# Softmax sums spread by 32 columns of ones in four strips of one bank, and the q and output projections trading places in PSUM

## What was changed

The product with ones makes the sums with 32 columns of ones instead of 64: each column half of each head goes into a strip of 32 partitions of its own, and all four strips lie in one PSUM bank. The copy of the sums is 512 wide instead of 1024, and four transfers instead of two bring them to `sum_t`. q of the next pair is projected into the second ring slot instead of `side`, and the output projection goes to `late` (banks 4 and 5) instead of that ring slot. The waits follow: the first maxima tile waits for q_high instead of q_low, the second one waits for the addition to y_tok, the first score waits for q_low, and q's projection waits for the previous pair's exponentials.

```diff
+SUM_ROWS = ((slice(0, 32), slice(32, 64)), (slice(64, 96), slice(96, 128)))
...
-        row_sum = sb("row_sum", [128, S], F32)
+        row_sum = sb("row_sum", [128, GROUP], F32)
...
-        RING_USERS = ["K", "O", "V", "S0", "S1", "S2", "S3", "S4", "S5", "S6", "S7", "S8", "SPREAD", "S9", "S10", "S11",
+        RING_USERS = ["K", "Q", "V", "S0", "S1", "S2", "S3", "S4", "S5", "S6", "S7", "S8", "SPREAD", "S9", "S10", "S11",
                       "S12", "S13", "S14", "S15"]
...
-                for h in range(2):
-                    sp.dma_start(sum_t[:, h, :], row_sum[64 * h:64 * h + 1, :].rearrange("a (p t) -> a p t", p=128))\
-                      .then_inc(sum_t_here, 16)
+                for c in range(2):
+                    for h in range(2):
+                        row = SUM_ROWS[c][h].start
+                        sp.dma_start(sum_t[ROWS[c], h, :], row_sum[row:row + 1, :].rearrange("a (p t) -> a p t", p=64))\
+                          .then_inc(sum_t_here, 16)
...
-                act.activation(row_sum[:, :], src, ACT.Copy).then_inc(sum_kept, 1)
+                act.activation(row_sum[:, :], src[:, 0:GROUP], ACT.Copy).then_inc(sum_kept, 1)
...
-                elif before == "O":
-                    pe.wait_ge(y_added, r.times(1, 1))
+                elif before == "Q":
+                    pe.wait_ge(q_low, n.times(1, 1))
...
             def max_tiles(n, m, first=False):
                 if m == 0 and not first:
-                    pe.wait_ge(q_low, n.times(1, 1))
+                    pe.wait_ge(q_high, n.times(1, 1))
...
+                if m == 1 and not first and n.number >= 3:
+                    pe.wait_ge(y_added, n.times(1, -2))
...
             def weigh(p, step, first, last):
+                if kt == 0 and c == 0 and last:
+                    pe.wait_ge(y_added, p.times(1, -1))
...
             def spread_sum(q, dst):
-                for c in range(2):
-                    for part in (1, 0):
+                for part in (1, 0):
+                    for c in range(2):
                         for h in range(2):
-                            mm = pe.matmul(dst[ROWS[h], c * 512:(c + 1) * 512], ones[:, 0:64],
-                                           sum_split[:, part, c, h, :], start=part == 1, stop=part == 0)
+                            mm = pe.matmul(dst[SUM_ROWS[c][h], 0:GROUP], ones[:, 0:32], sum_split[:, part, c, h, :],
+                                           start=part == 1, stop=part == 0)
...
             def pair(p, behind, last):
                     project(w_slot[n.parity], x_slot, 1, ring_of("K"), k_proj)
-                    project_q(n)
+                    ring_free(p, "Q", absent)
+                    project(w_slot[n.parity], x_slot, 0, ring_of("Q"), q_proj)
                 if behind == 2:
-                    ring_free(p, "O", absent)
-                    project_o(r, ring_of("O"))
+                    pe.wait_ge(o_kept, p.times(2))
+                    pe.wait_ge(row_max, n.times(MAXJ))
+                    project_o(r, late)
```

More of the change, by code:

```diff
@@ L541, in split_x, with keep_q @@
                 act.activation(x_split[:, b, 0, :], x_ps[b], ACT.Copy).then_inc(x_high, 1)
-            def keep_q(n):
+            def keep_q(n, src):
                 act.wait_ge(q_proj, n.times(1, 1))
-                act.activation(q_hi[n.parity][:, :], side, ACT.Copy, scale=Q_SCALE).then_inc(q_high, 1)
+                act.activation(q_hi[n.parity][:, :], src, ACT.Copy, scale=Q_SCALE).then_inc(q_high, 1)
             def keep_k(n, src, first=False):
@@ L601, in keep_sum @@
                 if not first:
-                    act.wait_ge(sum_t_here, q.times(32))
-                act.activation(row_sum[:, :], src, ACT.Copy).then_inc(sum_kept, 1)
+                    act.wait_ge(sum_t_here, q.times(64))
+                act.activation(row_sum[:, :], src[:, 0:GROUP], ACT.Copy).then_inc(sum_kept, 1)
             start = Pair(act, 0, 0)
@@ L609, in _ @@
             split_w(2)
-            keep_q(start)
+            keep_q(start, side)
             split_x(1)
@@ L629, in pair @@
                     keep_k(n, ring_of("K"), first)
-                    keep_q(n)
+                    keep_q(n, ring_of("Q"))
                     keep_v(n, ring_of("V"), first)
@@ L753, in ring_free @@
                     pe.wait_ge(sum_kept, q.times(1, 1))
-                elif before == "O":
-                    pe.wait_ge(y_added, r.times(1, 1))
+                elif before == "Q":
+                    pe.wait_ge(q_low, n.times(1, 1))
                 else:
                     pe.wait_ge(exped, p.times(STEPS, int(before[1:]) + 1))
-            def project_q(n):
-                pe.wait_ge(row_max, n.times(MAXJ))
-                project(w_slot[n.parity], x_slot, 0, side, q_proj)
             def max_tiles(n, m, first=False):
@@ L876, in pair @@
                 n, q, r = p.step(1), p.step(-1), p.step(-2)
-                absent = (("K", "V") if last else ()) + (() if behind else ("SPREAD",)) + (() if behind == 2 else ("O",))
+                absent = (("K", "Q", "V") if last else ()) + (() if behind else ("SPREAD",))
                 if not last:
@@ L981, in split_x, with part_q @@
                 dve.tensor_tensor(x_split[:, b, 1, :], x_ps[b], x_split[:, b, 0, :], ALU.subtract).then_inc(x_low, 1)
-            def part_q(n):
+            def part_q(n, src):
                 dve.wait_ge(q_high, n.times(1, 1))
-                dve.scalar_tensor_tensor(out=q_lo[n.parity][:, :], in0=side, scalar=Q_SCALE, in1=q_hi[n.parity][:, :],
+                dve.scalar_tensor_tensor(out=q_lo[n.parity][:, :], in0=src, scalar=Q_SCALE, in1=q_hi[n.parity][:, :],
                                          op0=ALU.mult, op1=ALU.subtract).then_inc(q_low, 1)
@@ L1009, in invert @@
             def invert(q, first=False):
-                dve.wait_ge(sum_t_here, q.times(32, 32))
+                dve.wait_ge(sum_t_here, q.times(64, 64))
                 if not first:
@@ L1039, in _ @@
             split_w(2)
-            part_q(start)
+            part_q(start, side)
             split_x(1)
@@ L1053, in pair @@
                 part_k(n, ring_of("K"))
-                part_q(n)
+                part_q(n, ring_of("Q"))
                 if behind == 2:
-                    add_y(r, ring_of("O"))
+                    add_y(r, late)
                 for m in range(MAXJ):
```

## What the kernel has to compute

```python
q, k, v = (split_heads(x @ w) for w in (w_q, w_k, w_v))       # 16 heads of 64
attn = softmax(einsum('bnqd,bnkd->bnqk', q, k) / 8)
o = einsum('bnqk,bnkd->bnqd', attn, v)                        # heads joined again
y = o @ w_proj + b_proj + x
x = layernorm(x + layernorm(y) * ln_gamma + ln_beta)
h = silu(x @ wg.T) * (x @ wu.T)
return layernorm(x + h @ wd.T)
```

## Baseline

| | before |
|---|---|
| median time | 1388.55 us |
| profiled execution, own time | 1387.39 us |
| its span | 1385.5 us |
| TensorE (PE) busy | 1322.4 us, 95% |
| VectorE (DVE) busy | 1030.1 us, 74% |
| ScalarE (ACT) busy | 816.1 us, 59% |
| GpSimd (POOL) busy | 1200.8 us, 87% |
| mean granted TensorE clock | 0.985 of full |
| one pair, at 704.43 to 742.91 us | 38.48 us |

### One profiled run, no edit

The page is one execution under the profiler, slowest core; times in us unless marked ns, Lnnn a source line. Parts: engine busy times, 40 slices in busy tenths (PEclk is TensorE's granted clock), DMA queues, the critical chain, the costliest instruction groups (busy, mean ns, idle before and its releaser), DMA issues.

```text
span 1385.5 us, 23701 instructions
## 1 busy us (share of the span) xinstructions
PE 1322.4 (95%) x9481; PEld 574.9 (41%) x9481; DVE 1030.1 (74%) x1048; ACT 816.1 (59%) x911; POOL 1200.8 (87%) x566
## 2 busy tenths in 40 slices
PE   3799999999999999999999999999999999998786
PEld 2234434444444443444444444344444444432454
DVE  5767777777787777777778777777777877776774
ACT  3355566665566556666556655666655665556344
POOL 6299999999999999999999999999999999999563
PEclk9799999999999999999999999999999999999899
DMA  4000000000000000010000000010000000000011
GB/s 150 7 9 24 24 24 24 14 28 24 24 24 24 25 24 24 24 32 10 24 24 24 24 25 24 24 40 17 10 25 24 24 24 24 19 19 17 2 39 38
DMA packets 44013, 35.79 MB, mean 26 GB/s; under 512 B 21377, under 2 KB 38913, under 8 KB 43905
## 3 DMA queue, kind: packets, MB, share of 16 engines
q1 hardware_dynamic: 42096, 31.93, 8.2%
q10 hardware_dynamic: 1808, 2.36, 0.5%
HBM read 23.33 MB, written 2.36 MB: 19 GB/s over the span
## 4 chain that ended last, share of the span: by engine, by line
PE 79%; DVE 9%; POOL 6%; ACT 4%; issue 1%; DMA 1%; POOLq 0%; ACTq 0%; DVEq 0%; SPq 0%
PE ps L817 30%; PE ps L797 23%; PE ps L802 8%; PE ps L777 7%; PE ps L730 6%; POOL prob_sum L468 4%; DVE q_lo L986 3%; DVE y_tok L1033 3%; ACT q_hi L546 2%; PE ps L828 2%; DVE tile_max L997 1%; POOL rstd L490 1%; PE ps L920 1%; PE ps L929 1%; ACT x_split L656 1%
## 5 line engine op out<-in xcount | busy, mean ns | idle before, releaser
L468 POOL TENSOR_TENSOR prob_sum<-prob_sum,probs 128x1024 f32<-128x1024 f32 (+1 forms) x384 | 971.0, 2529 | 55.0 <-POOL prob_sum L468 0.5
L997 DVE TENSOR_REDUCE tile_max<-ps 128x2 f32<-128x1024 f32 x512 | 589.0, 1215 | 197.0 <-PE ps L777 193.3
L581 ACT ACTIVATE probs<-ps 128x1024 f32<-128x1024 f32 x512 | 523.5, 1024 | 52.8 <-PE ps L802 23.3
L817 PE MATMUL ps<-probs,v_slot 128*64 128x512 f32 x2048 | 455.2, 595 | 0.0
L817 PEld LDWEIGHTS ps<-probs,v_slot 128*64 128x64 f32 x2048 | 153.9, 137 | 263.0 <-issue 244.0
L777 PE MATMUL ps<-k_hi,q_hi 64*128 64x512 f16 x1024 | 197.1, 382 | 12.1 <-DVE tile_max L997 11.8
L468 POOL TENSOR_TENSOR prob_sum<-probs 128x1024 f32<-128x1024 f32 (+1 forms) x64 | 148.8, 2326 | 65.7 <-ACT probs L581 65.7
L588 ACT ACTIVATE o_raw<-ps 128x512 f32<-128x512 f32 x64 | 38.2, 598 | 280.1 <-PE ps L817 280.1
L797 PE MATMUL ps<-q_hi,k_hi 64*128 64x512 f16 x1024 | 194.8, 377 | 4.4 <-DVE y_tok L1033 1.3
L797 PE MATMUL ps<-q_hi,k_lo 64*128 64x512 f16 x1024 | 194.2, 376 | 0.0
L797 PE MATMUL ps<-q_lo,k_hi 64*128 64x512 f16 x1024 | 194.2, 376 | 0.0
(11 more groups left out here) (93 smaller groups left out, 948.8 us busy)
## 6 DMA issues: line engine op xcount, KB each, us to landing
row_inv<-inv_dram SPq DMA_DIRECT2D x64, 256.0 KB, 3.7
w_slot<-w_split SPq DMA_DIRECT2D x31, 192.0 KB, 2.2
x_tok<-in_L_attn_x_dram SPq DMA_DIRECT2D x4, 512.0 KB, 13.3
x_slot<-x_split SPq DMA_DIRECT2D x4, 512.0 KB, 3.0
wp_slot<-in_L_attn_w_proj_dram SPq DMA_DIRECT2D x32, 64.0 KB, 2.0
out_dram<-x_split SPq DMA_DIRECT2D x8, 256.0 KB, 2.3
m_tile<-max_rows SPq DMA_DIRECT2D x64, 2.0 KB
sum_t<-row_sum SPq DMA_DIRECT2D x64, 4.0 KB, 2.0
```

What stands on the lines that cost most here:

```text
L468: pool.tensor_tensor(tot, a, probs[:, kt, heads, :], ALU.add).then_inc(summed, 1)
L581: act.activation(probs[:, step % KT, :, :], ring_of(f"S{step}").rearrange("p (h n) -> p h n", h=2), ACT.Exp).then_inc(exped, 1)
L817: mm = pe.matmul(o_ps[ROWS[h], :], v_slot[p.parity][:, kt, ROWS[h]], probs[:, kt, h, :], start=kt == 0, stop=kt == KT - 1)
L997: dve.tensor_reduce(tile_max[:, m // 2::KT, m % 2], couple_of(m).rearrange("p (h n) -> p h n", h=2), AX_X, ALU.max).then_inc(row_max, 1)
```

## Measured

New time over old: 0.9884, so faster.

The changed kernel takes 1372.09 us (median of four runs, 1369.64 to 1372.33) against 1387.43 us for the kernel before in the same comparison: ratio 0.9884, 95% interval 0.9867 to 0.9902. That is 15.3 us less.

A forecast was written before the change was run, and what follows sets the result against it. TensorE was taken to bound the 31 pair steps: 31 times 0.4 (12.4 us) plus 31 times 0.1 (3.1 us), about 15 us off 1388.55, gives 1373.5, stated as 1374.5 us for stalls that move, range 1369 to 1383.

The forecast's parts named there:

- That the four strips run side by side: Sums: in four strips of 32 the eight matmuls need two slots, 0.43 us, instead of four slots, 0.86 us.
- The rival forecast: Sums: four strips don't overlap, eight matmuls take 1.7 us, each pair pays 0.86 us more; about 1412 us; slower given 0.05.
- 0.45 us, so 0.4 us less per pair: Sums: the eight matmuls take 0.45 us instead of 0.86, over 31 pairs 12.4 us less.
- The allowance of 0.02 us: Sums: some loss for loading four weights in one slot, so 0.45 us was forecast where two slots are 0.43.
- So only about 0.1 us is kept: Head of the step: of 0.23 us saved, VectorE's maxima at 1.22 us each leave about 0.1 per pair, 3.1 us in all.
- The first score's wait: Head of the step: TensorE stands still about 0.23 us until y_tok has been added; with q in the ring this falls away.
- That the two added transfers pass unnoticed: After the sums: transfers delay the inverse about 1.2 us, sums come 0.8 us earlier, and a tile maximum lets both pass.
- The sum: Whole kernel: 12.4 us from the sums and 3.1 us from the head, about 15 us less than 1388.55, so 1373.5.
- for stalls that move: Whole kernel: the reason given for saying 1374.5 us where the terms came to 1373.5.

## Review

### Why the prediction came out near the measured time, and which of its steps failed

The main cause of the 15.3 us is time taken off TensorE, which sets the pace of every pair of heads. The usual pair takes 37.93 us instead of 38.49. Of these 0.55 us, 0.32 come from the sums and 0.23 from the head of the pair. Each part was run alone: the sums in four strips alone took 1378.41 us (9.6 us less, ratio 0.994), the two projections in each other's places alone 1380.84 us (7.1 us less, ratio 0.995). The forecast was 1374.5 us and 1372.09 were measured, but two of its terms were mis-sized in opposite directions and a third was put at nothing, so part of that nearness is luck.

- **That the four strips run side by side** was right. With the eight matmuls issued twice a pair became 0.43 us longer, two slots of 0.215 us. The rival forecast, that they run singly and the kernel takes 1412 us, fell. The Trainium skill, page "TensorE: Matmul & The Clock Gate", in the part on packing small matmuls, has matmuls in distinct column groups run together, started about 4 ns apart. This trace agrees: the four strips of a slot start 3 to 4 ns apart.
- **"0.45 us, so 0.4 us less per pair"**, the forecast for the sums, was too large a gain, because a cost was looked for in the wrong place. The allowance of 0.02 us was for loading four weights in a slot, and that costs nothing that the runs show. What is paid is 0.10 us when TensorE goes from the 64-column tiles of the product with v to 32-column tiles. It stayed 0.10 us when the sums were issued twice, and it appeared in full when the old kernel was given 32 columns of ones in its old two halves: the pair became 0.10 us longer. By the Trainium skill, page "TensorEngine Tiling (Array Packing)", under Key Properties, changing the tiling mode drains TensorE; the trace agrees, with 0.10 us here.
- **"So only about 0.1 us is kept" at the head** was the step that missed most. The forecast was that VectorE, which begins its maxima at the same moment as before, would be late with the seventh of them and hold back the ninth maxima tile (the prediction calls it the ninth score tile). The whole 0.23 us arrived instead, with the projections alone as with the whole change. The bound rested on 1.22 us per maximum, which is the duration of a single one. What sets the pace is the distance of one from the next, 1.13 us. Seven maxima then take 8.0 us and not 8.5: in the changed kernel the seventh ended at 711.24 us, and the tile that needs it started at 711.44 without a wait.
- **The first score's wait** was read rightly: in the kernel before it waited for the addition to y_tok, and 0.23 us of idle TensorE vanished when that wait moved to the second maxima tile, which starts 0.7 us after the addition has ended.
- **That the two added transfers pass unnoticed** was wrong in part. The median case did hold: the last packet lands 3.63 us after the first issue, the reciprocal comes at 4.23. But two transfers had left 1.18 us of slack (2.63 and 3.81), four leave 0.60, and packets are late now and then. In the old kernel the latest landing, at 3.64 us, still fell inside the slack; in the changed one five of 27 pairs lost 2.7 us together in the profiled run. That is chance in part: when the sums were issued twice, also with four transfers, no pair was late. With two transfers that read two strips each, and all else as changed, no pair was longer in two runs, but that edit also took away 60 small packets in each pair, so the slack alone is not shown to be what cured it.
- **The sum** came near because these errors had opposite signs: 0.08 us per pair too much for the sums, 0.13 too little for the head, and 2.7 us of late transfers against 1 us set aside "for stalls that move". 31 times 0.55 is 17 us, and 17 less 2.7 is 14.4, against the 15.3 measured.

What stays open: with two transfers of two strips each the pairs saved 2.7 us, yet the kernel took 1371.99 and 1370.98 us in two comparisons, not measurably less than 1372.09. Both profiled runs had TensorE's clock at its lower level for 17.0 us instead of 13.6 in the closing feed-forward part and took 1.8 to 2.0 us more there. Single executions of that kernel differ in the same way: 1369.92 us at a mean granted clock of 0.986 and 1372.73 us at 0.980. Six of its eight executions had 0.983 or less, while all four with four transfers had 0.984 or more. Among executions at 0.984 or more it took 1369.92 and 1370.28 us, the kernel with four transfers 1369.64 to 1372.33. So two transfers may gain a microsecond or two that the clock hides; neither that gain nor a link between the clock and the transfers is shown.

### What to carry to other kernels

A product with ones whose outputs are mere copies of one row can be made with 32 columns and four outputs side by side: here it halved the time of the sums, less 0.10 us for the change of tile width ahead of them, so keep products of one tile width together or make enough of them. Whether an engine keeps up is judged by the distance from the start of one of its instructions to the start of the next, not by the duration of a single one. A transfer added ahead of a wait is judged by its late cases: the slack in front of the wait has to hold the slow packet, not the median one. A single run can miss the late cases: with four transfers they came in two kernels of three.

### What the runs showed of the hardware that was not expected

- Going from 128x64 tiles to 128x32 tiles cost 0.10 us of TensorE's time, in five kernels alike (7.02 instead of 6.92 us from the product with v to the sums), whether two or four strips ran together. Another change of tile looks alike: from the last score matmuls in 64x128 tiles to the product with v in 128x64 tiles it is 0.32 us (712.30 and 712.62 in the changed kernel), where a slot is 0.215. No run tried that one by itself.
- The weights of all eight strip matmuls have load records within 0.12 us, and four loads in a slot slowed nothing: eight more matmuls took two more slots, 0.43 us.
- The small transfers of the sums (2 KB) are issued about 0.6 us apart and land about 1.8 us after the issue, but one landed 3.67 us after it. With transfers that read two strips each, none of 64 pairs' last packets landed later than 2.80 us after the first issue.
- The closing part, with gaps in TensorE's work, runs partly at the lower clock level, 1.2 GHz. In the first 11 us behind the last product with v TensorE was busy for 4.61 us, and the mean granted clock was 0.69:

```profile
1263.90:1275.00 11.10, 4.61 (x21) 3.65 (x18) 9.66 (x17) 2.37 (x3) 10.09 (x10) 0.69 0.21 55
1275.00:1290.00 15.00, 11.22 (x28) 5.41 (x28) 7.08 (x14) 4.01 (x9) 3.03 (x4) 0.77 0.00 0
1290.00:1370.00 80.00, 62.62 (x318) 39.53 (x317) 51.67 (x205) 37.62 (x82) 42.52 (x74) 0.96 0.12 34
```

Where it stayed low for 17.0 us instead of 13.6 before TensorE's last matmul, this part took about 2 us more (108.0 to 108.5 against 106.1 to 106.4 us in seven of eight profiled runs; one took 107.4 with 13.6). That is nearly as much as the late transfers cost together; a difference of that size is to be read in the pairs, not in the total.
